# Half-height row tiles in a graph-attention kernel, keys padded from PSUM, row sums crossed by ScalarE

**Profiler page.** How to read it: one execution, slowest core, us unless ns; L and a number is a source line. 1 busy time by engine, 2 the same in 40 slices (tenths; PEclk the granted TensorE clock), 3 DMA queues, 4 the chain that set the end, 5 groups by cost and what they waited for, 6 DMA issues and landing times.

```text
span 1929.5 us, 39467 instructions
## 1 busy us (share of the span) xinstructions
PE 1862.1 (97%) x14592; PEld 1421.1 (74%) x14592; DVE 1612.7 (84%) x2314; ACT 1289.6 (67%) x2059; POOL 672.8 (35%) x779
## 2 busy tenths in 40 slices
PE   7899999999999999999999999999999999999996
PEld 5677777777777777777767777777777777777774
DVE  4888888888888898887888888888788878888887
ACT  6676666666667676667767667666666666676663
POOL 1333333433333433334443333333333333333334
PEclk9999999999999999999999999999999999999998
DMA  5111111111211111112211111111121111111111
GB/s 183 34 50 56 61 50 50 66 51 50 67 50 50 67 50 50 61 56 93 94 50 50 57 60 50 56 61 50 50 66 51 50 50 57 59 50 60 40 34 45
DMA packets 63835, 112.66 MB, mean 58 GB/s; under 512 B 8768, under 2 KB 10944, under 8 KB 63680
## 3 DMA queue, kind: packets, MB, share of 16 engines
q1 hardware_dynamic: 63680, 110.27, 17.3%
HBM read 76.69 MB, written 33.55 MB: 57 GB/s over the span
## 4 chain that ended last, share of the span: by engine, by line
PE 89%; DVE 5%; ACT 3%; issue 2%; POOL 0%; DMA 0%; POOLq 0%; DVEq 0%; SPq 0%
PE ps_qk L348 13%; PE ps_qk L349 12%; PE ps_qk L350 12%; PE ps_s L375 10%; PE ps_z L348 6%; PE ps_z L350 6%; PE ps_z L349 6%; PE ps_v L348 6%; PE ps_v L349 6%; PE ps_v L350 6%; PE ps_y L454 5%; ACT e_s L505 2%; PE ps_t L355 1%; DVE xt_l L652 1%; DVE y_l L724 1%
## 5 line engine op out<-in xcount | busy, mean ns | idle before, releaser
L505 ACT ACTIVATE e_s<-t_s 32x512 f32<-32x512 f32 x1024 | 644.6, 629 | 279.3 <-DVE t_s L634 268.5
L348 PE MATMUL ps_qk<-xt_h,wqk_l 128*128 128x512 f32 x1024 | 416.6, 407 | 21.5 <-issue 11.8
L349 PE MATMUL ps_qk<-xt_l,wqk_h 128*128 128x512 f32 x1024 | 406.6, 397 | 0.0
L350 PE MATMUL ps_qk<-xt_h,wqk_h 128*128 128x512 f32 x1024 | 406.1, 397 | 0.0
L798 POOL TENSOR_SCALAR var_eps<-mean_var 128x1 f32<-128x1 f32 x128 | 29.6, 231 | 951.9 <-DVE mean_var L747 951.9
L493 ACT COPY k_x<-k_t 32x512 f32<-32x512 f32 x512 | 316.1, 617 | 41.1 <-PE ps_s L375 35.8
L755 POOL TENSOR_TENSOR e_s<-e_s,row_inv 128x1024 f32<-128x1024 f32 x128 | 246.4, 1925 | 217.8 <-DVE row_inv L641 217.8
L646 DVE STREAM_TRANSPOSE p_t<-e_s 64x1024 f32<-64x1024 f32 x256 | 316.4, 1236 | 4.5 <-POOL e_s L755 2.7
L348 PEld LDWEIGHTS ps_qk<-xt_h,wqk_l 128*128 128x128 f32 x1024 | 193.2, 189 | 88.5 <-issue 36.2
L375 PE MATMUL ps_s<-k_x,q_t 128*32 128x256 f32 x4096 | 247.1, 382 | 0.8 <-ACT q_t L482 0.8
L348 PE MATMUL ps_z<-wp_h,y_l 128*128 128x512 f32 x512 | 209.7, 409 | 29.4 <-DVE y_l L724 27.2
(11 more groups left out here) (50 smaller groups left out, 2570.2 us busy)
## 6 DMA issues: line engine op xcount, KB each, us to landing
x_in<-x_t SPq DMA_DIRECT2D x64, 256.0 KB, 2.8
x_res<-x SPq DMA_DIRECT2D x64, 256.0 KB, 2.9
hidden<-z_out SPq DMA_DIRECT2D x64, 256.0 KB, 2.1
x_in<-hidden SPq DMA_DIRECT2D x64, 256.0 KB, 2.7
x_res<-hidden SPq DMA_DIRECT2D x64, 256.0 KB, 2.7
out<-z_out SPq DMA_DIRECT2D x64, 256.0 KB, 2.1
w_stage<-wqkv SPq DMA_DIRECT2D x4, 1024.0 KB, 7.0
w_stage<-wqkv SPq DMA_DIRECT2D x4, 512.0 KB, 4.5
```

Source lines behind the costliest of these rows:

```text
L348: nc.tensor.matmul(ps, lhs_l(t), rhs_h(t), start=(t == 0), stop=False)
L349: nc.tensor.matmul(ps, lhs_h(t), rhs_l(t), start=False, stop=False)
L350: last = nc.tensor.matmul(ps, lhs_h(t), rhs_h(t), start=False, stop=(t == KT - 1))
L505: last = nc.scalar.activation(e[r_m:r_m + Q, :, nh, :], t[r_n:r_n + Q, :, mh, :], ACT.Exp, scale=SCALE)
```

**Timings so far.**

| what | busy or mean | share or count |
|---|---|---|
| median time | 1934.13 us | |
| span of the profiled execution | 1929.5 us | |
| TensorE matmuls | 1862.1 us | 97% |
| VectorE | 1612.7 us | 84% |
| ScalarE | 1289.6 us | 67% |
| scores matmul, 128 rows x 32, 256 columns | 382 ns | x4096 |
| values matmul, 128 rows x 32, 128 columns | 275 ns | x4096 |
| exponential, 32x512 | 629 ns | x1024 |
| k_x copy, 32x512 | 617 ns | x512 |
| row sum, 128x1024 | 1211 ns | x128 |
| quadrant copy red_x, 32x32 | 281 ns | x512 |
| transpose of p, 64x1024 | 1236 ns | x256 |
| eviction of ps_v, 128x512 | 691 ns | x128 |

**Reference program.**

```python
qkv = (x @ Wqkv + bqkv).reshape(b, n, 3, h, dh)
q, k, v = jnp.transpose(qkv, (2, 0, 3, 1, 4))
scores = jnp.einsum('bhnd,bhmd->bhnm', q, k) / sqrt(dh)
scores = jnp.where(adj + eye > 0, scores, finfo.min)
y = jnp.einsum('bhnm,bhmd->bhnd', softmax(scores), v)
y = jnp.transpose(y, (0, 2, 1, 3)).reshape(b, n, e)
x = layernorm(x + y @ Wproj + bproj)          # twice, with two sets of weights
```

**Patch.** Scores and values use row tiles of 64: keys are kept with two columns blocks per row half (scale 0 or 1 while leaving PSUM), the two row halves of the scores go to two banks of ps_s, and the two graphs of the values to two banks of ps_y. p_t holds no zero halves and is filled by one transpose. ScalarE makes the copies across quadrants between the row sum and its inverse, at the start of its slot. VectorE's slot has one order for all p. ps_t and ps_z share one bank, ps_zt, with a wait each way. Weights are loaded in eighths into three stages.

```diff
 def scores(par, p):
+    w = HL * NODES                                  # HL = 2
     for g in range(KT):
-        for b in range(2):
-            for nh in range(HALVES):
-                last = nc.tensor.matmul(ps_s[r:r + Q, g * HG * NODES:(g + 1) * HG * NODES]...,
-                    q_t[par][:, g, n0:n0 + Q], k_x[:, g, :, b * NODES:(b + 1) * NODES], ...)
+        for rt in range(RT):                        # RT = 2, ROWS = 64
+            rows, c0 = slice(ROWS * rt, ROWS * rt + ROWS), rt * E + g * w
+            for b in range(2):
+                for nh in range(HALVES):
+                    last = nc.tensor.matmul(ps_s[r:r + Q, c0:c0 + w]...,
+                        q_t[par][rows, g, n0:n0 + Q], k_x[par][rows, g, :, m0:m0 + NODES], ...)
...
 # values, in TensorE's slot
-for hh in range(HG):
-    nc.tensor.matmul(ps_y[DH * hh:DH * hh + DH, g * P:(g + 1) * P],
-        v_s[s.k % 2][:, DH * h:DH * h + DH], p_t[:, h, :, :]..., ...)
+for b in range(2):
+    rows = slice(NODES * b, NODES * b + NODES)
+    for hh in range(HG):
+        nc.tensor.matmul(ps_y[DH * hh:DH * hh + DH, b, g * NODES:(g + 1) * NODES],
+            v_s[s.k % 2][rows, DH * h:DH * h + DH], p_t[rows, place(g, hh), :], ...)
...
 # ScalarE
 def keep_qk(t, par, layer, count):
-    nc.scalar.activation(dst, ps_qk[t % 2][:], ACT.Identity, bias=b_qk[:, layer, c:c + 1]).then_inc(qk_kept, 1)
+    if t < KT:
+        for hl in range(HL):
+            last = nc.scalar.activation(k_x[par][:, t, hl, :], ps_qk[t % 2][:], ACT.Identity,
+                                        scale=half[:, hl:hl + 1], bias=b_kx[:, layer, hl, t:t + 1])
+    else:
+        last = nc.scalar.activation(q_t[par][:, t - KT, :], ps_qk[t % 2][:], ACT.Identity, ...)
+    last.then_inc(qk_kept, 1)
-def build_kx(par, p):
-    for hh in range(HG):
-        last = nc.scalar.copy(k_x[rows, :, hh, :], k_t[par][rows, :, p * P:(p + 1) * P])
-    last.then_inc(kx_built, 1)
+def cross_sums(count):
+    act.wait_ge(summed, count)
+    for qd in range(4):
+        last = nc.scalar.copy(red_x[Q * qd:Q * qd + Q, :], red[Q * (qd ^ 1):Q * (qd ^ 1) + Q, :])
+    last.then_inc(crossed, 1)
 def slot(s):
+    if s.has(1):
+        cross_sums(s.count(2))
     keep_tiles(s, QKA[s.p])
     keep_tiles(s, QKM[s.p])
-    if s.has(AHEAD) and s.p != GROUP - 1:
-        keep_next_xh(s, 0)
+    if s.has(AHEAD):
+        keep_next_xh(s)
     act.wait_ge(pv_done, s.count(1))
     nc.scalar.copy(y_h, ps_y).then_inc(yh_kept, 1)
-    build_kx(((s.k + 3) // GROUP) % 2, (s.k + 3) % GROUP)
     keep_tiles(s, QKB[s.p])
     act.wait_ge(shifted, s.count(3))
     exp(s.k % 2, (0,))
-    if s.p == GROUP - 2 and s.has(AHEAD + 1):
-        keep_next_xh(s, 1)
     exp(s.k % 2, (1,))
...
 # VectorE
+def sum_rows(b):
+    nc.vector.reduce_sum(red[:], e_s[b]...).then_inc(summed, 1)
+def invert_sum(count, steps):
+    dve.wait_ge(crossed, count)
+    nc.vector.tensor_tensor(row_sum[:], red[:], red_x[:], ALU.add)...
+    nc.vector.reciprocal(row_inv[:], row_sum[:]).then_inc(inv_ready, 1)
 def transpose_p(b):
-    for g in range(2):
-        last = nc.vector.transpose(p_t[rows, :, g, :], e_s[b][rows, :]...)
+    nc.vector.transpose(p_t[:], e_s[b]...).then_inc(pt_ready, 1)
 def slot(s):
-    if not v_early(s, 0):                  # not for p = 3
-        keep_v(s, 0)
-    if s.has(1) and QKM[s.p]:
-        dve.wait_ge(exp_done, s.count(2))
-        invert_sum(1 - b, steps)
-    if s.has(AHEAD) and s.p != GROUP - 1:
-        keep_next_xl(s, 0)
-    if s.has(1) and not QKM[s.p]:
-        dve.wait_ge(exp_done, s.count(2))
-        invert_sum(1 - b, steps)
+    if s.has(1):
+        dve.wait_ge(exp_done, s.count(2))
+        sum_rows(1 - b)
+    if not v_ahead(s, 0):
+        keep_v(s, 0)
+    if s.has(AHEAD):
+        keep_next_xl(s)
+    if s.has(1):
+        invert_sum(s.count(2), steps)
     dve.wait_ge(yh_kept, s.count(1))
     nc.vector.tensor_tensor(y_l, ps_y, y_h, ALU.subtract).then_inc(yl_kept, 1)
     add_mask()
     subtract_max(...)
     transpose_p(1 - b)
-    if s.has(1) and v_early(s, 1) and not v_ahead(s, 1):
-        keep_v(s, 1)
-    if s.p == GROUP - 2 and s.has(AHEAD + 1):
-        keep_next_xl(s, 1)
     ...
```

More of the change, by code:

```diff
@@ L48 @@
 HALVES = NODES // Q
+RT = 2
+ROWS = P // RT
+HL = HG // RT
+STAGES = 3
+PIECES = 8
+K0, K1, Q0, Q1, V0, V1, P0, P1 = range(PIECES)
 SLOTS = LAYERS * PAIRS
@@ L84, in gnn_kernel @@
         targets = [hidden, out]
-        w_stage = sb("w_stage", [P, KT, 2 * E])
+        w_stage = [sb(f"w_stage{b}", [P, KT, E // 2]) for b in range(STAGES)]
         wqk_h = sb("wqk_h", [P, KT, 2 * E], FP32R)
@@ L105, in gnn_kernel @@
         q_t = [sb(f"q_t{b}", [P, KT, TOK]) for b in range(2)]
-        k_t = [sb(f"k_t{b}", [P, KT, TOK]) for b in range(2)]
-        k_x = sb("k_x", [P, KT, HG, P])
+        k_x = [sb(f"k_x{b}", [P, KT, HL, TOK]) for b in range(2)]
+        half = sb("half", [P, HL])
+        b_kx = sb("b_kx", [P, LAYERS, HL, KT])
         v_s = [sb(f"v_s{b}", [P, E]) for b in range(2)]
@@ L137, in gnn_kernel @@
         bias_qk_in = sem("bias_qk_in")
-        wk_in = [sem(f"wk_in{half}") for half in range(2)]
-        wq_in = sem("wq_in")
-        w_rest_in = sem("w_rest_in")
+        w_in = [sem(f"w_in{b}") for b in range(STAGES)]
         x_loaded = [sem(f"x_loaded{b}") for b in range(4)]
@@ L163, in gnn_kernel @@
         dve_step = sem("dve_step")
+        summed = sem("summed")
+        crossed = sem("crossed")
         shifted = sem("shifted")
@@ L179, in gnn_kernel, with piece_of, stage_of, place @@
         V_CREDIT = YL_CREDIT = Z_CREDIT = 1
-        SOFTMAX_STEPS = 4
+        SOFTMAX_STEPS = 2
         POOL_STEPS = 3
-        W_HIGHS = 5
-        Q_COLS = slice(0, E)
-        K_HALVES = [slice(E, E + E // 2), slice(E + E // 2, 2 * E)]
+        HALF_E = E // 2
+        def piece_of(piece, qk, v, proj):
+            c = (piece % 2) * HALF_E
+            if piece in (K0, K1):
+                return qk[:, :, E + c:E + c + HALF_E]
+            return (qk if piece in (Q0, Q1) else v if piece in (V0, V1) else proj)[:, :, c:c + HALF_E]
+        def stage_of(layer, piece):
+            n = layer * PIECES + piece
+            return n % STAGES, LOADED * (n // STAGES + 1)
+        def place(g, hh):
+            return (hh // HL) * (H // RT) + g * HL + hh % HL
         class Slot:
@@ L237, in run_slots, with y_of, by_graph @@
                     between(layer + 1)
+        def y_of(ps):
+            return ps[:, :, 0:E // 2].rearrange("p b (g n) -> p b g n", g=KT)
+        def by_graph(y):
+            return y[:].rearrange("p (g b n) -> p b g n", g=KT, b=2)
         def v_ahead(s, plus):
             return not s.has(GROUP + plus)
-        def wait_qk_split(eng, layer):
-            eng.wait_ge(wk_low, 2 * (layer + 1))
-            eng.wait_ge(wq_low, layer + 1)
         block = ctx.enter_context(nc.Block())
@@ L259, in load_x, with load_w @@
                 sp.dma_start(x_in[b][:], t_sources[layer][bass.ds(row, P), :]).then_inc(x_loaded[b], LOADED)
[L261 to L274, removed]
+            def load_w(layer, piece):
+                at, _ = stage_of(layer, piece)
+                w = weights[layer][2 if piece in (P0, P1) else 0].rearrange("(t p) n -> p t n", p=P)
+                c = (piece % 2) * HALF_E + (E if piece in (K0, K1) else 2 * E if piece in (V0, V1) else 0)
+                sp.dma_start(w_stage[at][:], w[:, :, c:c + HALF_E]).then_inc(w_in[at], LOADED)
             sp.sem_inc(stored[0], LOADED)
             sp.sem_inc(stored[1], LOADED)
-            load_w_k(0, 0)
+            load_w(0, K0)
             for m in range(4):
                 load_x(0, m * P, m)
-            load_w_k(0, 1)
-            load_w_q(0)
+            load_w(0, K1)
+            load_w(0, Q0)
             with nc.allow_non_contiguous_dma(reason="biases by partition, once"):
@@ L298, in _ @@
             sp.dma_start(idn[:], ident).then_inc(ident_in, LOADED)
-            wait_qk_split(sp, 0)
-            load_w_rest(0)
+            sp.wait_ge(wq_low, 1)
+            load_w(0, V1)
+            sp.wait_ge(wq_low, 2)
+            load_w(0, P0)
+            sp.wait_ge(wv_low, 1)
+            load_w(0, P1)
             for m in range(8, LOAD):
@@ L305, in slot @@
             def slot(s):
[L306 to L311, removed]
+                switch = s.fixed and s.j == LOOPS and s.layer + 1 < LAYERS
+                if switch and s.k == 0:
+                    sp.wait_ge(wv_low, 2 * s.layer + 2)
+                    load_w(s.layer + 1, K0)
+                    sp.wait_ge(wp_low, 2 * s.layer + 2)
+                    load_w(s.layer + 1, K1)
+                    load_w(s.layer + 1, Q0)
+                if switch and s.k == GROUP - 1:
+                    sp.wait_ge(wk_low, 2 * s.layer + 3)
+                    load_w(s.layer + 1, Q1)
+                    sp.wait_ge(wk_low, 2 * s.layer + 4)
+                    load_w(s.layer + 1, V0)
+                if switch and s.k == GROUP + 2:
```

(179 more changed lines are left out.)

85 lines of the change are left out of this document (40 added, 45 removed).

**Outcome.** The edit cost 4.5% of the run time.

The changed kernel took 2020.45 us (2019.48 to 2021.15, 4 runs) against 1934.14 us: a ratio of 1.0448, 95% interval 1.0433 to 1.0463, some 86 us slower. The profiled execution has a span of 2018.7 us against 1929.5.

A forecast was written before the change was run, and what follows sets the result against it. It took TensorE to bound the kernel where the change acts. About 1.1 us more a group, 35 over 32 groups, less some 7 us of shorter start and layer switch, on 1934.14 us gave 1962 us, between 1915 and 1992.

The forecast's parts named there:

- the side: Whole kernel: slower, at a chance of 0.70; faster 0.24, within 0.2% 0.06.
- the wait itself: Slot after the late scores: values start at about 628.2 us, 3.0 us later, behind row sum and ps_v eviction.
- The cause it named: VectorE's slot: the row sum comes first and waits for the exponentials, with the eviction of ps_v behind it; 3.0 us later.
- The steps of a group: Layer 0, four slots: 14.4, 16.8, 13.9 and 14.7 us, 59.8 against 58.64, about 1.1 us more a group.
- the step from p = 3 to p = 0: Layer 0, second step of the group: 16.8 us against 18.03 before.
- Tile speed: TensorE, per pair: scores 1.75 to 1.0 us, values 1.0 to 0.6; about 1.2 us gained, 4.6 a group.
- The start: Start of the kernel and layer switch: shorter, some 7 us taken off the total.
- the longer groups: All 32 groups: about 1.1 us more each, 35 us in all.
- The other side: VectorE's ring 3 us shorter, TensorE keeps over 2 us a group, ending at about 1870 us; faster had chance 0.24.

**Why the prediction was right on the side and wrong on the size.**

The prediction, 1962 us with a range of 1915 to 1992, had the side and the first half of the mechanism; the measured 2020.45 us lies 28 us above its range. The step that failed is the stretch behind the wait in the slot with p = 3, the last of each group of four: the sum had the wait itself, but nothing for the lower clock in which TensorE ran after it. That clock cost 57 us.

**The cause it named is the main cause.** It said that VectorE's new order, row sum first, puts the eviction of ps_v (into v_s, which the value products need) and the next xt_l (which the next key tile needs) behind the exponentials in the slot with p = 3, since the slot ahead of it computes its scores late. That is shown from both sides. With the old order in that one slot the changed kernel took 1885.28 us, 135 less, and 47 under the kernel before; with nothing but the new order the kernel before took 2047.55 us, 115 more. With the eviction of ps_v alone put ahead of the row sum the time stayed at 2018.95 us: 106.9 us of waits for v_s went, and the waits for xt_l rose by 102.0.

**The steps of a group.** It put the value products of the four slots 14.4, 16.8, 13.9 and 14.7 us apart, 59.8 for a group. Measured in layer 0: 13.84, 18.76, 13.90 and 14.92, together 61.42, against 58.64 before; over the whole run a group is 61.1 on the mean, against 58.6. Three of the four hold within 0.6 us. (Two small slips do not matter: its own times give 14.3 for the first step, 613.90 to 628.2, and the eviction that it calls done at 623.65 began there and took 0.69 us.) The one that failed is the step from p = 3 to p = 0, mis-sized by 2 us: ten dense matmuls behind the wait run mostly 0.43 us apart and not 0.23, at a granted clock of 0.50. The prediction counted the wait and not what the wait does to the clock. With extra matmuls laid into the wait, the values starting no sooner, this step took 16.73 us, close to the 16.8 of the forecast, and the span fell by 57 us, from 2018.7 to 1961.7. This term makes most of the difference between the 28 us that were forecast and the 86 that were measured.

The Trainium skill, page "TensorE: Matmul & The Clock Gate", section "What's actually happening" of Part 1, says that the lower clock is the default and that activity lifts it. The traces agree: 0.50 behind the wait of 3.8 us, 1.00 in the same place when the wait was filled.

**Tile speed.** It estimated 1.0 us for the scores of a pair and 0.6 for the values, from 1.75 and 1.0. The scores came close at 0.97 us (621.21 to 622.18); the values took 0.78 (622.18 to 622.96), so the gain was 1.0 us a pair and not 1.15. In the slot with p = 3 a gain there only lengthens the wait for v_s, as the row sum ahead of the eviction sets its end.

**The start.** It took off 7 us for a shorter start and layer switch. But the first values start at 66.7 us, not at 57.1, behind a wait of 9.1 us for v_s (3.9 before). The same order is at work there: VectorE evicts ps_v at 65.87 us, behind the row sum of 64.74, where before it did so at 56.38, ahead of the sum of 60.94. In the kernel before with nothing but the new order the first values start at 61.93 us, so the order accounts for 4.8 of the 9.6 us; what the other 4.8 come from was not tried.

**Luck.** From the first value product to the last it is 1940.3 us against 1860.8, 79.5 more. Less the 57 us of the clock, 22 are left, where the forecast had 35 for the longer groups: 13 too high, while the start came out some 17 above what it took off. These two misses nearly cancel, so it is partly chance that the kernel with the filled wait took 1963.31 us, within 2 us of the forecast.

**The other side.** The counter-argument, that v_s or the sum would be ready 3 us sooner and TensorE would keep its gain, ending at about 1870 us, fell: values waited 3.8 us for v_s in all fourteen groups of layer 0, and some 3.3 us in layer 1. The 1885 us of the kernel with the old order in that slot lies near its 1870, but there an edit, and not a shorter chain, brings the eviction sooner.

**What to carry to other kernels.**

When an engine runs its queue in order, as VectorE does here, the price of a reordering is read from what each wait holds up behind it: short evictions that free another engine belong ahead of a reduction that waits for a long chain. When two results that the same engine needs hang on one late wait, moving one of them gained nothing here (2018.95 against 2020.45 us); moving both gained 135 us. A wait on TensorE that comes back in each period can have a second price, the half clock behind it; here waits of 3.3 to 3.8 us did, it came to 57 us beside a net loss of 86, and work without use in the gap took it away.

**What the runs showed of the hardware that was not expected.**

- In the changed kernel 64 matmuls in 64x32 tiles with 64 moving columns, each with its own weight load, ran in 0.78 us, 12.2 ns from start to start on the mean (622.18 to 622.96); with 128 columns it was 15.2 ns (621.21 to 622.18). Doubling the number of instructions did not hold the small products back. The Trainium skill, page "TensorE: Matmul & The Clock Gate", section "Wait — 56ns, not 53.3ns?", gives about 25 ns as the least distance from one start to the next, without a word on tiles; these rows are under it, and the measurement decides.
- Waits of one length had unequal prices. In the kernel before with the new order, values that had waited 2.89 us ran in 1.94 us, and the key-tile matmuls behind them kept some 0.43 us apart for ten steps; in the next group, after 2.91 us, the values ran in 1.52 us and only five steps were that slow. In layer 1 of the same kernel values ran in 1.08 us, the full-clock time, after a wait of 2.47 us. What decides between them was not tried.
- The change left the exponentials alone (643.7 us of ScalarE's time, 644.6 before), and ScalarE was busy for 58% of the span; still the chain of work that ended last has 16% on their line (2% before). A share of busy time says little about which engine sets the end.
